# The neighbour term of the last layer as an outer product on TensorE

### Which function is being tuned?

```python
def _L3_gnn_ref(node_feats, adj_matrix, w_self, w_neigh):
    adj_f = adj_matrix.astype(node_feats.dtype)
    s = adj_f @ node_feats[:, 0]
    ...
    neigh_term = s[:, None] * jnp.sum(w_neigh, axis=1)[None, :]
    return jax.nn.relu(node_feats @ w_self.T + neigh_term)
...
x = _layernorm(x + _L3_gnn_ref(x, adj, L3_gnn_w_self, L3_gnn_w_neigh), axis=-1)
```

### What does the change do?

The column form of `s` goes, with its small matmuls and its copy. The projection's accumulation stays open after its two matmuls, and a third one adds the 32 partitions of `srow` of that tile times 32 rows of `wsumb`. VectorE's separate add goes; the relu and residual instruction reads PSUM. The loop of TensorE over groups of four tiles is written out for all 32 tiles.

```diff
-                for b in range(2):
-                    pe.wait_ge(u3["s_out"], b + 1)
-                    for k in range(GROUP):
-                        at = (b * GROUP + k) * GROUP
-                        mm = pe.matmul(ps[:, 6, at:at + GROUP], srow[:, at * P // GROUP:(at + GROUP) * P // GROUP],
-                                       cf[:, C_SEL:C_SEL + GROUP], start=True, stop=True)
-                mm.then_inc(u3["s_col"], 1)
...
                     for k in range(KD):
-                        mm = pe.matmul(bank, x3T[v][:, k * P:(k + 1) * P], w3s[:, k, :], start=(k == 0), stop=(k == KD - 1))
-                    mm.then_inc(u3["proj"], 1)
+                        pe.matmul(bank, x3T[v][:, k * P:(k + 1) * P], w3s[:, k, :], start=(k == 0), stop=False)
+                    if t % HALF == 0:
+                        pe.wait_ge(u3["s_out"], t // HALF + 1)
+                    at, part = (t // HALF * GROUP + t % GROUP) * P, t // GROUP % GROUP * COLS
+                    pe.matmul(bank, srow[part:part + COLS, at:at + P], wsumb[part:part + COLS, :], start=False,
+                              stop=True).then_inc(u3["proj"], 1)
...
-                with pe.Fori(1, T // X3B - 1) as i:
...
+                for t in range(T):
+                    if t + 1 < T:
+                        turn(t + 1, (t + 1) % 2, (t + 1) % X3B)
+                    project(t, t % 2)
...
-                act.wait_ge(u3["s_col"], 1)
-                act.activation(s_col.rearrange("p (b j k) -> p b j k", j=GROUP, k=GROUP),
-                               ps[:, 6, 0:T].rearrange("p (b k j) -> p b j k", k=GROUP, j=GROUP), ACT.Copy).then_inc(u3["s_col"], 1)
...
-                def add_term(t, v):
+                def combine(t, b):
                     dve.wait_ge(u3["proj"], t + 1)
-                    dve.scalar_tensor_tensor(out=term[v], in0=wsumb, scalar=s_col[:, bass.ds(t, 1)], in1=ps[:, 4 + v, 0:D],
-                                             op0=ALU.mult, op1=ALU.add).then_inc(u3["termed"], 1)
-
-                def combine(t, b):
-
-                    dve.wait_ge(u3["termed"], t + 1)
                     dve.wait_ge(u3["norm"], t + 1)
-                    dve.scalar_tensor_tensor(out=y_of(t), in0=term[b % 2], scalar=0.0, in1=x3b[b], op0=ALU.max, op1=ALU.add).then_inc(u3["combined"], 1)
+                    dve.scalar_tensor_tensor(out=y_of(t), in0=ps[:, 4 + b % 2, 0:D], scalar=0.0, in1=x3b[b], op0=ALU.max, op1=ALU.add).then_inc(u3["combined"], 1)
```

More of the change, by code:

```diff
@@ L1633, in project @@
                     for k in range(KD):
-                        mm = pe.matmul(bank, x3T[v][:, k * P:(k + 1) * P], w3s[:, k, :], start=(k == 0), stop=(k == KD - 1))
-                    mm.then_inc(u3["proj"], 1)
-                turn(0, 0, 0)
-                for j in range(X3B):
-                    turn(j + 1, (j + 1) % 2, (j + 1) % X3B)
-                    project(j, j % 2)
-                with pe.Fori(1, T // X3B - 1) as i:
[L1642 to L1648, removed]
+                        pe.matmul(bank, x3T[v][:, k * P:(k + 1) * P], w3s[:, k, :], start=(k == 0), stop=False)
[4 more added lines that the diff above has]
+                              stop=True).then_inc(u3["proj"], 1)
+                turn(0, 0, 0)
+                for t in range(T):
+                    if t + 1 < T:
+                        turn(t + 1, (t + 1) % 2, (t + 1) % X3B)
+                    project(t, t % 2)
             @block.scalar
@@ L1745, in _ @@
                 dve.sem_inc(u3["parts"], 1)
-                dve.wait_ge(u3["wsum"], 2)
-                dve.wait_ge(u3["s_col"], 2)
                 def y_of(t):
                     return ys[:, bass.ds(t, 1), 0:D].rearrange("p a n -> p (a n)")
-                def add_term(t, v):
+                def combine(t, b):
                     dve.wait_ge(u3["proj"], t + 1)
-                    dve.scalar_tensor_tensor(out=term[v], in0=wsumb, scalar=s_col[:, bass.ds(t, 1)], in1=ps[:, 4 + v, 0:D],
-                                             op0=ALU.mult, op1=ALU.add).then_inc(u3["termed"], 1)
-                def combine(t, b):
-                    dve.wait_ge(u3["termed"], t + 1)
                     dve.wait_ge(u3["norm"], t + 1)
-                    dve.scalar_tensor_tensor(out=y_of(t), in0=term[b % 2], scalar=0.0, in1=x3b[b], op0=ALU.max, op1=ALU.add).then_inc(u3["combined"], 1)
+                    dve.scalar_tensor_tensor(out=y_of(t), in0=ps[:, 4 + b % 2, 0:D], scalar=0.0, in1=x3b[b], op0=ALU.max, op1=ALU.add).then_inc(u3["combined"], 1)
                 def stats(t, v):
@@ L1777, in batch @@
                         t = b * BATCH + j
-                        if j < BATCH:
-                            add_term(t, j % 2)
                         if j:
```

### Where does the old version spend its time?

The page is one execution under the profiler, slowest core; times in us unless marked ns, Lnnn a source line. Parts: engine busy times, 40 slices in busy tenths (PEclk is TensorE's granted clock), DMA queues, the critical chain, the costliest instruction groups (busy, mean ns, idle before and its releaser), DMA issues. The chain is left out here.

```text
span 1168.0 us, 16197 instructions
## 1 busy us (share of the span) xinstructions
PE 824.1 (71%) x4411; PEld 527.4 (45%) x4412; DVE 745.5 (64%) x2434; ACT 386.7 (33%) x791; POOL 407.2 (35%) x422
## 2 busy tenths in 40 slices
PE   2689999999999999521535677774276376771974
PEld 2245555555555555200423455553264354551553
DVE  3767777777777777640756888993354465672375
ACT  0734434434433431000001112232243254441365
POOL 0000000000000000366357777761777677771000
PEclk9799999999999999755667889997588698896997
DMA  9346655556655564125357888983347744445012
GB/s 272 59 79 133 134 123 132 118 122 132 133 130 130 119 127 109 49 51 145 119 149 230 272 272 282 307 285 97 103 135 122 167 138 139 141 122 182 1 54 90
DMA packets 88672, 166.55 MB, mean 143 GB/s; under 512 B 21201, under 2 KB 58067, under 8 KB 84528
## 3 DMA queue, kind: packets, MB, share of 16 engines
q0 software_dynamic: 30656, 110.16, 39.1%
q1 hardware_dynamic: 57968, 55.85, 14.7%
HBM read 175.89 MB, written 35.03 MB: 181 GB/s over the span
## 5 line engine op out<-in xcount | busy, mean ns | idle before, releaser
L385 PE MATMUL ps<-s_region,s_adj 128*128 128x512 f16 x1024 | 251.1, 384 | 5.3 <-ACT s_region L451 5.1
L1072 POOL DMA_INDIRECT s_region<-rows,s_region x175 | 175.2, 1001 | 85.8 <-issue 60.6
L1072 POOL DMA_INDIRECT s_region<-x,s_region x143 | 148.5, 1038 | 73.1 <-issue 71.6
L269 POOL DMA_DIRECT2D s_adj<-in_adj_tiles x32 | 17.1, 536 | 430.9 <-ACT s_adj L465 381.4
L1381 PE MATMUL ps<-s_region,s_cf 128*128 128x256 f32 x350 | 104.2, 458 | 73.9 <-ACT s_region L1413 73.9
L385 PEld LDWEIGHTS ps<-s_region,s_adj 128*128 128x128 f16 x1024 | 97.9, 98 | 116.8 <-issue 20.1
L1439 DVE CUSTOM_DVE_ANT_0 ps<-s_region 128x256 f32<-128x256 f32 x175 | 69.0, 456 | 105.9 <-DMA s_region<-x,s_region 105.5
L1381 PEld LDWEIGHTS ps<-s_region,s_cf 128*128 128x128 f32 x350 | 77.1, 231 | 99.1 <-ACT s_region L1413 64.5
L465 ACT ACTIVATE s_adj<-s_adj 128x2048 f16 (+1 forms) x56 | 106.2, 1898 | 0.0
L1148 PE MATMUL ps<-s_region,s_cf 128*128 128x256 f32 x350 | 97.0, 435 | 0.0
L1230 DVE TENSOR_TENSOR s_region<-s_region,ps 128x1024 f32<-128x1024 f32 (+8 forms) x32 | 51.5, 1610 | 60.4 <-DMA s_region<-rows,s_region 60.4
(11 more groups left out here) (197 smaller groups left out, 1381.0 us busy)
## 6 DMA issues: line engine op xcount, KB each, us to landing
s_adj<-in_adj_tiles POOLq DMA_DIRECT2D x32, 1024.0 KB, 8.1
rows<-s_region SPq DMA_DIRECT2D x64, 264.0 KB, 2.4
s_region<-yst SPq DMA_DIRECT2D x4, 1032.0 KB, 9.1
s_adj<-in_x SPq DMA_DIRECT2D x4, 1024.0 KB, 10.4
s_region<-in_x SPq DMA_DIRECT2D x32, 128.0 KB, 2.1
x<-s_comb SPq DMA_DIRECT2D x32, 128.0 KB, 3.8
q<-s_weights SPq DMA_DIRECT2D x32, 128.0 KB, 4.3
s_region<-x SPq DMA_DIRECT2D x32, 128.0 KB, 2.3
```

What stands on the lines that cost most here:

```text
L385: mm = pe.matmul(BANK_A[u], mask, xp[:, c, :], start=(c == 0), stop=(c == T - 1))
L1072: pool.indirect_dma_start(out=out_ap, out_offset=None, in_=src, in_offset=bass.IndirectOffsetOnAxis(ap=idx, axis=0), bounds_check=last, oo ...
```

### How long did it take before?

| what | us |
|---|---|
| median of 3 runs (1165.1 to 1170.51) | 1169.3 |
| profiled execution, its own time | 1169.63 |
| profiled execution, span | 1168.0 |
| PE busy in the whole span | 824.1 |
| PE busy, 1098 to 1168 us | 46.19 |
| DVE busy, 1098 to 1168 us | 46.09 |
| ACT busy, 1098 to 1168 us | 42.51 |
| ACT per tile: L1663 mean, L1677 mean, L1681 mean | 0.596, 0.589, 0.368 |

### What was predicted before the run?

The prediction took TensorE to become the bound at 1.5 us a tile; its terms, 4 + 2 - 1.2 - 2.2 = +2.6 us, gave 1171.9 us. It predicted 1171.5 us, 8 times in 10 between 1165 and 1178 us.

### Faster or slower?

Run time went up by 4.0%.

| kernel | median us | ratio to the kernel before, 95% interval |
|---|---|---|
| before (4 runs) | 1169.9 | |
| changed (4 runs, 1215.31 to 1216.79) | 1216.28 | 1.0404 [1.0375, 1.0434] |

The change makes the kernel 46.4 us slower. The traces differ where the change acts: TensorE's adjacency matmuls of `s` begin at 1082.79 us before and at 1082.62 us after, so nothing was lost ahead of them; the span grew from 1168.0 to 1213.8 us behind them.

What follows compares the result with a forecast made beforehand.

Steps and rivals of the forecast that it cites:

- the spell is bounded in time, so I count +2 us: Batches 2 and 3, after the pause between batches: some four tiles take 3.0 instead of 2.1 us, counted as +2 us.
- I count them like the others, 0.43 us: Last layer's tile loop: the outer product's two 256-column records cost 0.43 us at full clock, 0.85 at half, despite 32 partitions.
- step from 1.32 to 1.5 us: Last layer's tile loop: TensorE needs 1.5 us a tile; about 26 tiles at full clock lose 0.15 us each, +4 us.
- The selector matmuls and the copy behind them: Ahead of the last layer's loop: they leave the path, so TensorE turns tile 0 straight after the adjacency matmuls, -2.2 us.
- The shorter chain at a batch's end: At each batch's end and at the start: about 0.3 us saved net of the longer accumulation, -1.2 us in all.
- VectorE's 32 adds of 0.480 us: Last layer's loop: VectorE loses these instructions; most of that lies beside TensorE and buys nothing.
- TensorE becomes the bound: Last layer's tile loop: no engine was the bound alone; with the outer product TensorE needs 1.5 us a tile and is.
- the sum of +2.6 us: Whole kernel: 4 + 2 - 1.2 - 2.2 = +2.6 us, giving 1171.9 us, hardly over the spread of earlier runs.
- TensorE's denser work holds the clock up between batches: Between batches: a rival way to only the savings remaining, about 1163 us; faster by over 0.5% had chance 0.13.

### Why was the prediction wrong?

**The main cause.** The kernel went from 1169.9 to 1216.28 us because TensorE's clock stayed at 1.2 GHz from the first pause between batches to the end: a tile took 3.47 us there instead of 1.86 at full clock, for 24 tiles. With the outer product done over all 128 partitions instead of 32 (the column sums in 32 of them, zeros in the other 96) and nothing else undone, the clock came back after the pauses and the kernel took 1171.16 us, ratio 1.0007 to before. With the 32-partition form kept and six extra matmuls in each pause, the clock never fell in the trace and the kernel took 1178.57 us. The rest of the loss, some 8 us, belongs to the 32-partition form as well: with the pauses filled it was still 7.4 us slower than the form over 128 partitions.

**Failed step: "the spell is bounded in time, so I count +2 us".** The prediction took the half-clock spell of the kernel before (a mean of 0.77 in one 8 us stretch of batch 3) as one that ends by itself, and had four tiles at 3.0 instead of 2.1 us; that makes 3.6 us, of which it counted 2. In the changed kernel the spell did not end: granted clock 0.50 in every stretch from 1122 us on. The term of +2 us measured 38 us (37.7 us came back when only the pauses were filled).

**Why the clock stayed down.** Once a tile TensorE goes from matmuls on 128 rows (input partitions) to one on 32, and back. One unread 32-partition matmul a tile, put into the kernel before, gave 1217.06 us; a 64-partition one 1209.64 us, the clock down to the end in its trace; a 128-partition one 1176.83 us. So a matmul on fewer than 128 rows in every tile keeps the clock from coming back, and not the added load, the written-out loop or VectorE's read of PSUM. Whether it does so by its few rows or by the changes of row count around it stays open. Twice the rows hardly helped. The same number of 32-partition matmuls, two by two behind every second tile, gave 1183.91 us with the clock coming back, but it was back each time before the first pair ran, within two tiles of 128-partition work alone. The Trainium skill, "TensorE: Matmul & The Clock Gate" (What's actually happening), says the low clock is the default and activity releases it. The trace agrees only with care: 8.00 us of recorded PE busy time in 8 did not release it here. The records count the breaks as busy; whether the breaks are the reason is not shown.

**Mis-sized step: "I count them like the others, 0.43 us".** The two records of the outer product were to add 0.43 us to TensorE's 1.07 us a tile, 1.5 us in all. Over 128 partitions that is what came: 1.51 us, and 2.98 at half clock. Over 32 partitions a tile took 1.86 us at full clock and 3.47 at half, so the changes of row count cost 0.35 us a tile at full clock, 0.49 at half: the weight loads no longer ran ahead (0.33 us idle before each, 0.65 at half). The prediction's step from 1.32 to 1.5 us was also summed low: it is 0.18 us a tile and not 0.15, 4.7 us for 26 tiles and not 4. The Trainium skill, "TensorEngine Tiling (Array Packing)" (Key Properties), says that changing the tiling mode drains the engine; the trace agrees as far as it shows lost time at each change, those 0.35 us a tile.

**Right: the savings, off the main path as far as they went.** The selector matmuls and the copy behind them were to give 2.2 us at the start: VectorE's first relu and residual began at 1100.55 us instead of 1102.72, 2.2 us earlier, 0.2 of which lay ahead of the adjacency matmuls. The shorter chain at a batch's end was to give 0.3 us net of the longer accumulation: from the start of the first batch's last projection to the start of the next batch's first one it took 4.22 instead of 4.46 us, 0.24 us less. VectorE's 32 adds of 0.480 us bought little else, as foreseen: afterwards VectorE waited 82.3 us for the outer product.

**Right as a mechanism: TensorE becomes the bound.** With the clock coming back and no breaks, the costs and savings nearly cancelled (1171.16 us), as the sum of +2.6 us had it. On the clock the prediction named only one rival, a faster one: TensorE's denser work holds the clock up between batches. Over 128 partitions the clock still fell in two of three pauses, and over 32 it did not come back; a spell without an end was not among the rivals.

### What carries over to other kernels?

Before a matmul on 32 or 64 partitions goes into a stream of 128-partition ones, price the two changes of row count (0.35 us here), and pad it to 128 partitions with zeros if there is room: here that costs the same two records and saved 45 us. Where TensorE pauses between stretches, read the granted clock after each pause, and ask whether what follows can win the clock back, not only whether it is busy; a few matmuls in the pause, or the matmuls on few rows put together, can be worth far more than their own time.

### What did the runs show of the hardware?

A matmul of 32 or of 64 partitions between 128-partition ones costs about 0.35 us more at full clock than one of 128 partitions with the same columns (1.86 against 1.51 us a tile). A stream with one such matmul in every tile held the full clock for as long as it was not interrupted (1.00 through 32 tiles with filled pauses), but once it was lost did not regain it in 87 us (1115 to 1202 us). With 128-partition matmuls alone it was back 3.8 and 5.3 us after TensorE's restart in the kernel before. A pause does not always lose it: one of 3.15 us and one of 2.34 us left it at 1.00, one of 2.19 us lost it. In the state at half clock most stretches show TensorE busy for 8.00 of 8.00 us, so the busy line hides both the breaks and the halved clock; mean nanoseconds of one record (430 against 576) and the clock column show them.
